# One root for two stacked norms, bias products of 128 rows, and a router without its division

### Which function is being tuned?

```python
def _layernorm(x):                       # mean 0, variance v / (v + eps)
    return (x - mean(x)) / sqrt(var(x) + eps)
def rmsnorm(x, w):
    return w * rsqrt(mean(x * x) + EPS) * x

# L0_ffn and L2_ffn get layernorm(x) as their input x:
h = x + attention(rmsnorm(x, ln1_w), ...)
out = h + moe(rmsnorm(h, ln2_w), ...)
# L0_attn: q, k, v = y @ W.T + b, and o @ Wo.T + bo;  L1_attn: ... + bo;  L2_ffn router: x @ router_w + router_b
# L0_ffn router: softmax over 8 experts, the best two, their weights divided by their sum
```

### Which lines change?

The double norm becomes one helper. It works out both factors from the one variance that is already there: the first root's argument is 1 / (v + eps), the second's 1 / (v / (v + eps) + eps); one ScalarE instruction takes both roots; `xn` is made straight from `x` with the product of the two, and `h` is made from `x` after the turned groups have been copied out. The bias rows are laid out with 127 rows of zeros below, and their products run over 128 rows of ones. The L0 router leaves out the division of the softmax, as the two best weights are divided by their sum later anyway.

```diff
-    "l0a": [..., ("bqkv", 1, (384,)), ("bo", 1, (256,))],
+    "l0a": [..., ("bqkv", P, (384,)), ("bo", P, (256,))],
 # the same for "bo" of l1a and "rb" of l2f
+    def first_row(b):
+        return np.concatenate([b.reshape(1, -1), np.zeros((P - 1, b.size), np.float32)])
...
+class NormTwice:
...
+    def dve(self):
+        k, dve, v, r = self.k, self.k.dve, self.k.sig("v"), self.r
+        var = k.mv[:, :, 1]
+        dve.tensor_scalar(r[:, 1, :], var, EPS, None, ALU.add).then_inc(*v.tick())
+        dve.wait_ge(*v.now())
+        dve.reciprocal(r[:, 0, :], r[:, 1, :]).then_inc(*v.tick())
+        dve.wait_ge(*v.now())
+        dve.tensor_tensor(r[:, 1, :], r[:, 0, :], var, ALU.mult).then_inc(*v.tick())
+        dve.wait_ge(*v.now())
+        dve.tensor_scalar(r[:, 1, :], r[:, 1, :], EPS, None, ALU.add).then_inc(*v.tick())
+        dve.wait_ge(*v.now())
+        dve.reciprocal(r[:, 1, :], r[:, 1, :]).then_inc(*k.sig("mean_square").tick())
+        dve.wait_ge(*k.sig("root")(1))
+        dve.tensor_tensor(self.both[:, :], r[:, 0, :], r[:, 1, :], ALU.mult).then_inc(*v.tick())
+        dve.wait_ge(*v.now())
+        for i in range(NT):
+            dve.tensor_scalar(self.xn[:, i, :], self.src[:, i, :], k.mv[:, i, 0:1], self.both[:, i:i + 1],
+                              ALU.subtract, ALU.mult).then_inc(*k.sig("normed").tick())
+    def dve_first(self):
+        k = self.k
+        for i in range(NT):
+            k.dve.tensor_scalar(self.h[:, i, :], self.src[:, i, :], k.mv[:, i, 0:1], self.r[:, 0, i:i + 1],
+                                ALU.subtract, ALU.mult).then_inc(*k.sig("v").tick())
+    def act(self):
+        k = self.k
+        k.act.wait_ge(*k.sig("mean_square")(1))
+        k.act.activation(self.r[:, :, :], self.r[:, :, :], ACT.Sqrt).then_inc(*k.sig("root").tick())
...
     if bias is not None:
-        last = k.pe.matmul(out, k.ones[0:1, :], bias, start=False, stop=True)
+        last = k.pe.matmul(out, k.ones, bias, start=False, stop=True)
...
 # l0_ffn, and the same in l2_ffn
             def at_dve():
-                ln.dve(False, 1, collected=True)
-                k.dve.wait_ge(*normed(8))
-                rn.dve(True, 2)
+                norm.dve()
                 turn.dve()
+                norm.dve_first()
...
 # l0f_router
             dve.wait_ge(*ex(1))
-            dve.tensor_reduce(sm[:, :], pr[:, :, :], AX.X, ALU.add).then_inc(*v.tick())
-            dve.wait_ge(*v.now())
-            dve.reciprocal(sm[:, :], sm[:, :]).then_inc(*v.tick())
-            dve.wait_ge(*v.now())
-            dve.tensor_tensor(pr[:, :, :], pr[:, :, :], bc(sm), ALU.mult).then_inc(*v.tick())
             slots.dve(pr)
```

More of the change, by code:

```diff
@@ L57 @@
 LAYOUT = {
-    "l0a": [("wqkv", P, (2, 384)), ("wo", P, (2, 256)), ("bqkv", 1, (384,)), ("bo", 1, (256,))],
+    "l0a": [("wqkv", P, (2, 384)), ("wo", P, (2, 256)), ("bqkv", P, (384,)), ("bo", P, (256,))],
     "ssm": [("inp", P, (256,)), ("cw", P, (2, 4)), ("cb", P, (2,)), ("xw", P, (2, 40)), ("dtw", 8, (256,)), ("dtb", P, (2,)), ("alog", P, (2, 16)), ("dsk", P, (2,))],
@@ L62 @@
             ("bq", P, (2,)), ("bk", P, (2,)), ("bv", P, (2,)), ("cqw", P, (2, 3)), ("cqb", P, (2,)),
-            ("ckw", P, (2, 3)), ("ckb", P, (2,)), ("ssm", P, (2, 256)), ("dsk", P, (2,)), ("bo", 1, (256,))],
+            ("ckw", P, (2, 3)), ("ckb", P, (2,)), ("ssm", P, (2, 256)), ("dsk", P, (2,)), ("bo", P, (256,))],
     "l1f": [("wg", P, (2, 1024)), ("wu", P, (2, 1024)), ("wd", P, (8, 256))],
@@ L68 @@
             ("qru", 64, (256,)), ("rk", P, (2, 128)), ("ow", P, (2, 256)),
-            ("rw", P, (2, 7)), ("rb", 1, (7,))],
+            ("rw", P, (2, 7)), ("rb", P, (7,))],
     "l3a": [("wqkv", P, (2, 288)), ("wo", P, (2, 256))],
@@ L110, in pack_inputs @@
         "w_l0a": pk("l0a", dict(wqkv=kt(np.concatenate([spread(g[a + "Wq"]), g[a + "Wk"], g[a + "Wv"]]).T), wo=kt(spread(g[a + "Wo"].T)),
-                                bqkv=np.concatenate([spread(g[a + "bq"]).ravel(), g[a + "bk"], g[a + "bv"]]), bo=g[a + "bo"])),
+                                bqkv=first_row(np.concatenate([spread(g[a + "bq"]).ravel(), g[a + "bk"], g[a + "bv"]])), bo=first_row(g[a + "bo"]))),
         "w_l0x": ssm("L0_xattn_"), "w_l1x": ssm("L1_xattn_"),
@@ L117, in pack_inputs @@
                                 ckw=kt(g[h + "convk_w"].reshape(256, 3)), ckb=col(g[h + "convk_b"]),
-                                ssm=kt(g[h + "ssm_kernel"].T), dsk=col(g[h + "D_skip"]), bo=g[h + "bo"])),
+                                ssm=kt(g[h + "ssm_kernel"].T), dsk=col(g[h + "D_skip"]), bo=first_row(g[h + "bo"]))),
         "w_l1f": pk("l1f", dict(wg=kt(g[q + "w_gating"][0]), wu=kt(g[q + "w_gating"][1]), wd=kt(g[q + "w_linear"]))),
@@ L125, in pack_inputs @@
                                 kvu=np.concatenate([g[m + "k_u_w"], g[m + "v_u_w"]], 1), rk=kt(g[m + "rope_k_w"]),
-                                qru=np.concatenate([g[m + "q_u_w"], g[m + "rope_q_w"]], 1), ow=kt(g[m + "o_w"]), rw=kt(g[m + "router_w"]), rb=g[m + "router_b"])),
+                                qru=np.concatenate([g[m + "q_u_w"], g[m + "rope_q_w"]], 1), ow=kt(g[m + "o_w"]), rw=kt(g[m + "router_w"]), rb=first_row(g[m + "router_b"]))),
         "w_l3a": pk("l3a", dict(wqkv=kt(np.concatenate([g[t + "q_w"], g[t + "k_w"], g[t + "v_w"]]).T), wo=kt(g[t + "o_w"].T))),
@@ L327, in act, with __init__ @@
         self.k.act.activation(self.r[:, :], self.r[:, :], ACT.Sqrt).then_inc(*self.k.sig("root").tick())
+class NormTwice:
+    def __init__(self, k, cx, tag, xn, h, src):
+        sb = k.buffers(cx, tag)
+        self.k, self.xn, self.h, self.src = k, xn, h, src
+        self.r, self.both = sb("r", [P, 2, NT]), sb("both", [P, NT])
+    def dve(self):
[25 more added lines that the diff above has]
+        k.act.activation(self.r[:, :, :], self.r[:, :, :], ACT.Sqrt).then_inc(*k.sig("root").tick())
 QUARTERS = ((0, 0), (0, 4), (1, 0), (1, 4))
@@ L1478, in l0_ffn @@
             xn = k.buffers(c2, "l0f_")("xn", [P, NT, D])
-            ln, rn, turn = Norm(k, c2, "l0f_ln", h, k.x), Norm(k, c2, "l0f_rn", xn, h), Turned(k, xT, xn, w["ln1"])
-            normed = k.sig("normed")
+            norm, turn = NormTwice(k, c2, "l0f_nn", xn, h, k.x), Turned(k, xT, xn, w["ln1"])
             def at_dve():
-                ln.dve(False, 1, collected=True)
-                k.dve.wait_ge(*normed(8))
-                rn.dve(True, 2)
+                norm.dve()
                 turn.dve()
+                norm.dve_first()
             k.act.wait_ge(*k.loaded("l0f"))
@@ L1490, in l0_ffn @@
             at_dve()
-            ln.act(1)
-            rn.act(2)
+            norm.act()
             turn.act()
-            turn.pe(lambda n: normed(8 + n))
+            turn.pe(k.sig("normed"))
             k.barrier()
@@ L1914, in l0f_router @@
         sb = k.buffers(cx, "l0f_")
-        pr, mx, sm = sb("pr", [P, NT, 8]), sb("mx", [P, NT]), sb("sm", [P, NT])
+        pr, mx = sb("pr", [P, NT, 8]), sb("mx", [P, NT])
         norm, turn = Norm(k, cx, "l0f_rn2", xn, h), Turned(k, xT, xn, w["ln2"])
@@ L3067, in l2_ffn @@
                 xn, lo, rot = s2("xn", [P, NT, D]), s2("lo", [64, 2, TOK]), s2("rot", [P, 2, 32, 8])
-                ln, rn, turn = Norm(k, c2, "l2f_ln", h, k.x), Norm(k, c2, "l2f_rn", xn, h), Turned(k, xT, xn, w["ln1"])
+                norm, turn = NormTwice(k, c2, "l2f_nn", xn, h, k.x), Turned(k, xT, xn, w["ln1"])
                 def heads(t, n):
@@ L3077, in at_pe @@
                 def at_pe():
-                    turn.pe(lambda n: normed(8 + n))
+                    turn.pe(normed)
                     turn.wait_tile(pe, 7)
@@ L3111, in at_dve @@
                 def at_dve():
-                    ln.dve(False, 1, collected=True)
-                    dve.wait_ge(*normed(8))
-                    rn.dve(True, 2)
+                    norm.dve()
                     turn.dve()
+                    norm.dve_first()
                     for t in range(NT):
```

### Where does the old version spend its time?

The page is one execution under the profiler, slowest core; times in us unless marked ns, Lnnn a source line. Parts: engine busy times, 40 slices in busy tenths (PEclk is TensorE's granted clock), DMA queues, the critical chain, the costliest instruction groups (busy, mean ns, idle before and its releaser), DMA issues. The chain is left out here.

```text
span 2691.9 us, 35334 instructions
## 1 busy us (share of the span) xinstructions
PE 2074.6 (77%) x12705; PEld 1439.0 (53%) x12752; DVE 1546.2 (57%) x2962; ACT 1088.4 (40%) x2187; POOL 1037.4 (39%) x1072
## 2 busy tenths in 40 slices
PE   6666759999947888846535988877999978797755
PEld 2233347667637778743303544545777845554444
DVE  6877655544444555545687555544555645366476
ACT  3245535454513444422273254533444424212544
POOL 2866617556635665652154133331223222100011
PEclk8756779999968999978757888989999989798777
DMA  4222110000014444420101000020000000010010
GB/s 137 73 56 57 49 50 14 17 12 16 5 52 162 153 154 161 138 81 0 47 0 38 2 3 4 3 100 4 1 1 1 1 1 3 13 36 1 2 38 16
DMA packets 48429, 114.56 MB, mean 43 GB/s; under 512 B 5472, under 2 KB 18144, under 8 KB 46976
## 3 DMA queue, kind: packets, MB, share of 16 engines
q1 hardware_dynamic: 46720, 108.10, 12.5%
q0 software_dynamic: 1536, 4.20, 0.5%
HBM read 100.09 MB, written 11.14 MB: 41 GB/s over the span
## 5 line engine op out<-in xcount | busy, mean ns | idle before, releaser
L1792 POOL TENSOR_SCALAR l0f_probs<-l0f_probs,l0f_tot 128x128 f32<-128x128 f32 (+1 forms) x256 | 201.6, 806 | 141.8 <-DVE l0f_tot L1739 141.2
L2014 PE MATMUL ps<-l0f_xh,l0f_wh 128*128 128x256 f32 x480 | 148.9, 310 | 49.3 <-DVE l1x_dBu L645 28.3
L1258 DVE TENSOR_REDUCE l2a_a_max<-ps 128x6 f32<-128x768 f32 x128 | 119.5, 954 | 87.5 <-PE ps L1110 87.0
L3029 POOL TENSOR_TENSOR l2x_probs<-l2x_probs,l2x_rc 128x512 f32<-128x512 f32 x64 | 66.5, 1039 | 254.9 <-DVE l2x_rc L2930 254.9
L1314 POOL TENSOR_SCALAR_AFFINE_SELECT l2a_a_probs<-l2a_a_probs 128x256 f32<-128x256 f32 (+1 forms) x192 | 88.3, 484 | 170.5 <-ACT l2a_a_probs L1220 148.4
L2129 POOL TENSOR_TENSOR l0f_wl<-l0f_raw,l0f_wh 128x1024 fp32r<-128x1024 f32 x60 | 141.8, 2374 | 18.1 <-ACT l0f_wh L2054 18.1
L2016 PE MATMUL ps<-l0f_xh,l0f_wl 128*128 128x256 f32 x480 | 140.8, 293 | 0.0
L2015 PE MATMUL ps<-l0f_xl,l0f_wh 128*128 128x256 f32 x480 | 140.5, 293 | 0.0
L1663 ACT ACTIVATE l0f_probs<-ps,l0f_neg 128x128 f32<-128x128 f32 (+1 forms) x256 | 104.3, 424 | 87.2 <-DVE l0f_neg L1729 87.2
L670 POOL TENSOR_TENSOR l1x_y<-l1x_y,l1x_hc 128x512 f32<-128x512 f32 x64 | 80.7, 1282 | 127.9 <-DVE l1x_hc L661 127.9
L2870 ACT ACTIVATE l2x_probs<-ps,l2x_neg,l2x_rs 128x256 f32<-128x256 f32 x128 | 71.0, 559 | 145.5 <-DVE l2x_neg L2920 145.5
(11 more groups left out here) (732 smaller groups left out, 5826.4 us busy)
## 6 DMA issues: line engine op xcount, KB each, us to landing
l0f_raw<-in_e_l0f SPq DMA_DIRECT2D x60, 512.0 KB, 3.8
l0x_bc<-scratch_bc SPq DMA_DIRECT2D x32, 512.0 KB, 4.8
l0f_raw_d<-in_e_l0f SPq DMA_DIRECT2D x60, 256.0 KB, 3.7
scratch_rows<-zero SPq DMA_DIRECT2D x1, 3840.0 KB, 19.1
l0f_xb<-scratch_rows SPq DMA_DIRECT2D x15, 256.0 KB, 4.1
scratch_results<-l0f_yb SPq DMA_DIRECT2D x15, 256.0 KB, 4.3
l0f_slab<-in_g_l0f SPq DMA_DIRECT2D x8, 448.0 KB, 3.4
l1f_raw<-in_w_l1f SPq DMA_DIRECT2D x1, 3072.0 KB, 9.9
```

The costliest lines, as they stand in the source:

```text
L1258: dve.tensor_reduce(M[:, 2 * half:2 * half + 2, j, :], src.rearrange("p a (c n) -> p a c n", c=NB_), AX.X, ALU.max).then_inc(*unit_max.tick())
L1792: last = pool.tensor_scalar(pr[:, u % 3, a, r], pr[:, u % 3, a, r], tot[:, u % 3, qt, a:a + 1], None, ALU.mult)
L2014: pe.matmul(out, hi, xh[:, j % 2, c, :], start=c == 0, stop=False)
```

### What were the times without the change?

| | |
|---|---|
| time, median of 3 runs | 2692.68 us |
| span of the profiled execution | 2691.9 us |
| TensorE busy | 2074.6 us (77%), 12705 matmuls |
| VectorE busy | 1546.2 us (57%), 2962 instructions |
| ScalarE busy | 1088.4 us (40%), 2187 instructions |
| GpSimd busy | 1037.4 us (39%), 1072 instructions |

### Did it help?

The kernel now needs 0.79% less time.

The changed kernel takes 2669.42 us (median of four runs, 2668.18 to 2676.74) against 2692.55 us of the kernel before in the same series. The medians differ by 23.1 us; the ratio is 0.9921, 95% interval 0.9907 to 0.9935. Forecast were 2674 us, with a range of 2668 to 2682.

What follows compares the result with a forecast made beforehand. The prediction took a serial chain as the bound: VectorE up to the first turned tiles, TensorE in projections with a bias. 4.1 + 6 + 3 + 3 + 2 + 0.7 = 18.8 us saved gave 2674 us, range 2668 to 2682.

Steps and rivals of the forecast that it cites:

- The double norm: Entries of both feed-forward blocks: `xn` 6.3 us sooner before its costlier read; net 4.1 us in L0, 6 us in L2.
- the bias products: Projections with a bias: about 0.4 us a tile saved, 3 us in each of both output projections, 2 us in q, k, v.
- the division left out: Router division: three small instructions fewer, about 0.7 us.
- The step on `h`: Feed-forward entries: of the 2.67 us for `h`, 1.9 show before the L0 barrier; in L2 `h` is hidden.
- The q, k and v projection of the L0 attention: Saves as much on TensorE as an output projection, but VectorE is busy there too: 2 us.
- The L2 router's products of 7 columns: Bias products in the L2 router: claimed to save nothing.
- The rival, that the clock gave the gain: Posed with the experiments, no chance given: stages gave little; TensorE's granted clock, 0.862 before and 0.867 after, gave the rest.

### Why was the prediction right, and where its terms were off?

The cause: two serial chains became shorter. The double norm gives 10.2 us (4.1 at the L0 entry, 6.1 at the L2 entry), the bias products of 128 rows give 10.2 us (2.9 in each of three float32 projections, 1.5 in the L2 router), and the division left out gives 0.6, read from the trace alone. That is 21.0 of the 24.8 us between the two profiled executions. The measured medians differ by 23.1 us; 18.8 were forecast, and 2669.42 us lies in the range of 2668 to 2682, near its lower end. The mechanisms were right, and two small terms were too low. The remaining 2 us by the medians lie in stages whose code is the same. Nothing forecast them, so that the time stayed inside the range with them is luck.

**The double norm was sized right.** The prediction gave it 4.1 us in the L0 block and 6 us in the L2 block. It counted VectorE's instructions ahead of the first turned tiles. Behind the change `xn` starts 1.6 us after its chain began, instead of 7.97 us. The second statistics and the first round of `h` are gone from that path. The step on `h` held too: it ends 1.8 us behind ScalarE's last copy at the L0 barrier (1.9 were forecast), and in the L2 block, where it was forecast to be hidden, VectorE waits 9.51 us for TensorE after it. With `h` put ahead of `xn` again the entries came 0.6 and 2.6 us later, so most of the gain is the work that vanished, and about 3 us of it is the better place for `h`. With the double norm alone the kernel took 2679.01 us, against 2695.72 of the kernel before in that series; 10.4 us of the difference stand in the two entries.

**The bias products were explained right, and under-sized in two places.** The prediction read 0.4 us a tile (128 tokens, six matmuls) out of a projection with a bias (1.68 us for the six) and one without (0.22 us a matmul), and laid it to weight loads that don't overlap where one row and 128 rows alternate. After the change a tile takes 1.29 us. With 64 rows in place of 128 it takes 1.69 again, and the weight loads stand idle for 0.33 us at each change of extent: it is the change that costs, not the single row. Products of 64 rows behind one another do overlap: in the kernel before a load of 64 rows ran 0.21 us ahead of its matmul, behind another of 64 rows. The Trainium skill, "TensorE: Matmul & The Clock Gate", section "Why this matters for your kernels", has a single matmul of 32 rows take as long as one of 128. The traces agree in kind: of the two matmuls of a bias product over 256 columns, the shorter took 0.374 us with one row, 0.376 with 64 and 0.379 with 128.

The terms that were off:
- The q, k and v projection of the L0 attention was put at 2 us, as VectorE is busy there too. It gave 2.9, like the other two projections. VectorE's own last copy came only 1.75 us sooner (38.72 us into the span instead of 40.47), but what the stage ended on was TensorE's next products, which read what VectorE had finished before. They started at 35.74 instead of 39.50; 0.8 us of that lead was there ahead of the first bias product, as TensorE began the stage at a granted clock of 0.50 before and of 1.00 after.
- The L2 router's products of 7 columns were put at nothing, and no reason was given. They gave 1.5 us: a tile went from 0.85 to 0.67 us at the high clock and from 1.47 to 1.28 at the low one. The view leaves out short idle times, so the rows showed none at these products; the 0.19 us a tile showed only in their starts (2329.33, 2330.18 and 2331.03 us before the change).

**TensorE's clock moved most of the rest, and nothing forecast it.** Stages whose code is the same gave about 4 us on balance between the two profiled executions. The largest gain is in the L3 attention: the same 116 matmuls, from 2476 us on before, took 24.0 us at a granted clock of 0.64 before, and 20.4 us at 0.92 after. The largest loss is in the L2 attention, 242.4 us at 0.88 instead of 240.0 at 0.89. 1.00 stands for 2.4 GHz, 0.50 for 1.2 GHz. The rows of the L3 attention at 2482.62 us and its like, before and after:

```profile
2482.62 0.80 PE L1137 MATMUL ps<-l3a_a_QT,l3a_a_KT 50*128 50x512 f32 x2 [1.45 <-DMA l3a_a_QT<-l3a_a_mrow]
```

```profile
2461.92 0.50 PE L1180 MATMUL ps<-l3a_a_QT,l3a_a_KT 50*128 50x512 f32 x2 [1.39 <-DMA l3a_a_QT<-l3a_a_mrow]
```

TensorE had done the same in both, and waited 1.45 and 1.39 us for the same transfer; then one went on at the lower level and the other at the higher. No run here shows why. The same two times came back in the other profiled executions: 20.4 us with the double norm alone and with bias products of 64 rows, 23.9 and 24.0 us with the bias products alone and with `h` put ahead of `xn` again. So the three kernels with the new double norm and `h` behind `xn` had the short time, and the other three the long one. With one profiled execution of each, that may be chance or an effect of the change; if it is an effect, 3.6 us more belong to the double norm and its order.

The rival, that the clock gave the gain, fails on the size: the shortened stages hold 21.0 us, read inside stages and not from the whole. But it bounds what a whole time can tell. With the bias products alone the kernel took 2690.05 us over a range of 13 us in ten runs, 5.7 us less than before instead of the 11 expected, while each of its tiles took the same 1.29 us; in its profiled execution the L2 block's attention took 72.5 us at a clock of 0.81 for what took 66.0 at 0.91. With the double norm alone the gain was 16.7 us, with 10.4 in the two entries. The two gains add up to 22.4 us, near the 23.1 of the whole change, but that is luck: neither is what its own stages hold. Whether a change of the stages' starts favours one level or the other in a lasting way stays open.

### What carries over to other kernels?

Keep the row extent of neighbouring products alike: a bias as a product of one row between products of 128 rows cost 0.4 us a tile here, a bias laid out with 127 rows of zeros took it back, and 64 rows did not. Where two norms follow each other, work out the second factor from the first variance and make the tensor that the next engine waits for first; put the other one where an engine waits anyway, and count it in full where a barrier follows. Size such changes by the starts of like rows inside the stage, as the whole time carries several us of TensorE's clock.

### What did the runs show of the hardware?

A change of row extent between float32 products, from 1 or 64 rows to 128 and back, stops the weight load from running ahead of its matmul. With 256 columns at the high clock that left the loads idle for 0.33 us and cost about 0.2 us of time for each change (1.68 to 1.69 us for six matmuls with two changes, 1.29 without). Between products of one extent, 128 rows or 64, the load ran 0.21 to 0.22 us ahead.

A small instruction on VectorE can also last long: the first of the L2 entry (128 x 8) took 3.50 us in both kernels while GpSimd filled a tile of 128 x 4096 in 3.51 us beside it, where the same shape took 0.17 us in the L0 block. No run took the fill away, so that it is the cause is not shown.
